# Attention scores and maxima in four column groups, with a rearranged front, in a fused layernorm, attention and expert kernel

**Profiler page.** One profiled execution on the slowest core, in us unless ns is written; L12 is line 12 of the kernel. 1 busy time (PEld: TensorE's weight loads), 2 busy tenths in 40 slices (PEclk: granted clock), 3 DMA queues, 4 the chain that ended last, 5 costly groups with the idle time before them and its releaser, 6 DMA issues.

```text
span 1217.9 us, 15337 instructions
## 1 busy us (share of the span) xinstructions
PE 1159.4 (95%) x5916; PEld 489.8 (40%) x5916; DVE 818.7 (67%) x1173; ACT 682.7 (56%) x1257; POOL 193.8 (16%) x144
## 2 busy tenths in 40 slices
PE   5999779999999999999999999999999999999998
PEld 5753336666666522232233322223322223422323
DVE  6479723333343788888877888887788888688812
ACT  4665331111111377776765767766576776567785
POOL 2525643444432200010000001000001000000000
PEclk9999989999999999999999999999999999999999
DMA  6744694777331103223031350330404213011001
GB/s 223 196 136 146 204 269 109 161 161 156 105 100 18 18 1 53 36 53 53 9 45 23 66 88 1 52 53 2 87 2 87 41 13 54 1 36 36 1 2 35
DMA packets 69032, 89.25 MB, mean 73 GB/s; under 512 B 9760, under 2 KB 52256, under 8 KB 68832
## 3 DMA queue, kind: packets, MB, share of 16 engines
q1 hardware_dynamic: 61584, 75.37, 28.1%
q0 software_dynamic: 7376, 12.92, 4.8%
HBM read 58.34 MB, written 29.52 MB: 72 GB/s over the span
## 4 chain that ended last, share of the span: by engine, by line
PE 82%; DVE 11%; ACT 2%; issue 1%; DMA 1%; POOL 1%; SPq 1%; ACTq 0%; DVEq 0%; POOLq 0%
PE PS L1447 19%; PE PS L1338 18%; PE PS L1486 17%; PE PS L1408 9%; PE PS L1424 8%; DVE marks L1003 5%; PE PS L1224 2%; PE PS L1379 2%; ACT expP L777 2%; PE PS L1344 1%; PE PS L1396 1%; DVE arena L853 1%; DVE arena L982 1%; DMA qkbuf<-qk 1%; PE PS L1206 1%
## 5 line engine op out<-in xcount | busy, mean ns | idle before, releaser
L1003 DVE TENSOR_REDUCE marks<-PS 128x1 f32<-128x1024 f32 x512 | 605.0, 1219 | 193.5 <-PE PS L1338 102.6
L777 ACT ACTIVATE expP<-PS 128x512 f32<-128x512 f32 x1024 | 531.6, 602 | 257.7 <-PE PS L1486 255.6
L1447 PE MATMUL PS<-expP,Vg 128*17 128x512 f32 x2048 | 269.5, 598 | 1.0 <-ACT expP L777 0.6
L1338 PE MATMUL PS<-arena 96*128 96x512 bf16 x512 | 153.7, 381 | 6.2 <-DVE marks L1003 6.2
L1486 PE MATMUL PS<-qkbuf 99*128 99x512 bf16 x512 | 157.3, 381 | 1.0 <-ACT expP L777 1.0
L1486 PE MATMUL PS<-arena 99*128 99x512 bf16 x512 | 155.2, 381 | 2.2 <-ACT expP L777 2.2
L750 ACT ACTIVATE arena<-PS,arena 128x512 f32<-128x512 f32 x64 | 44.0, 687 | 191.1 <-PE PS L1408 191.1
L1338 PE MATMUL PS<-qkbuf 96*128 96x512 bf16 x448 | 134.5, 381 | 7.8 <-DVE marks L1003 5.7
L1408 PE MATMUL PS<-arena,expP 128*128 128x512 f32 x256 | 121.8, 598 | 0.0
L1424 PE MATMUL PS<-expP,arena 128*128 128x256 f32 x512 | 114.2, 379 | 0.0
L537 POOL COPY Vg<-V 128x544 f32<-128x544 f32 x16 | 10.7, 712 | 643.9 <-PE PS L1447 643.9
(11 more groups left out here) (183 smaller groups left out, 798.0 us busy)
## 6 DMA issues: line engine op xcount, KB each, us to landing
expP<-fc SPq DMA_DIRECT2D x16, 1024.0 KB
qkbuf<-qk SPq DMA_DIRECT2D x96, 128.0 KB, 5.6
arena<-qk SPq DMA_DIRECT2D x96, 128.0 KB, 5.8
qk<-arena SPq DMA_DIRECT2D x16, 384.0 KB, 3.6
qk<-arena SPq DMA_DIRECT2D x16, 336.0 KB, 2.9
qkbuf<-x SPq DMA_DIRECT2D x8, 512.0 KB, 8.8
table<-qkbuf POOLq DMA_DIRECT2D x8, 512.0 KB, 7.5
acc<-expP SPq DMA_DIRECT2D x8, 512.0 KB, 3.0
```

Source lines behind the costliest of these rows:

```text
L777: nc.scalar.activation(expP[:, p % RING * PAIRS_KT + i // G4, i % G4, :], PS[:, score_bank(g, tile, last), :], ACT.Exp, scale=SCALE).then_ ...
L1003: return nc.vector.tensor_reduce(nmax[:, which, n], PS[:, bank:bank + 2, :].rearrange("p b k -> p (b k)"), AX.X, ALU.max, negate=True)
L1338: ins = mm(PS[:, bank + half, :], q[:, j, qt * P:(qt + 1) * P], k[:, j, half * 512:(half + 1) * 512], start=True, stop=True)
L1447: ins = mm(PS[LO * j:LO * j + VW, PVB, :], Vg[:, g % 2, kt, j, :], expP[:, p % RING * PAIRS_KT + i // G4, j, :], start=kt == 0, stop=kt == ...
```

**Timings so far.**

- median of 3 runs: 1219.45 us (1219.16 to 1223.66)
- profiled execution: 1219.8 us, span 1217.9 us, 15337 instructions
- PE busy: 1159.4 us (95%), 5916 matmul instructions
- weight loads busy: 489.8 us (40%)
- DVE busy: 818.7 us (67%)
- ACT busy: 682.7 us (56%)
- POOL busy: 193.8 us (16%)
- granted PE clock: full in all slices of the page

**Reference program.**

```python
xn = layernorm(x)
# attention, 16 heads of 16, query and key are sums of a plain and a rotated projection
query, key, value = heads(...), heads(...), heads(...)
attn = softmax(einsum('bhqd,bhkd->bhqk', query, key) / scale)
attention = einsum('bhqk,bhkd->bhqd', attn, value) @ Wo + bo
# experts: each of 8 experts takes the 512 tokens with its highest scores
vals, idx = top_k(((tanh(xn @ gate_w.T) + 1) / 2).T, 512)
y = layernorm(xn[idx], gamma, beta)
o = (gelu(y @ fc1.T + b1) @ fc2.T + b2) * vals
ffn = xn.at[idx].add(o)
return x + attention + ffn
```

**Modification.** Scores and maxima of the attention stage are issued by a new helper `in_groups`: four matmuls of 32 stationary columns each, which go to the four groups of 32 PSUM partitions, in the place of one matmul of 128 columns. The maxima within the experts (`first_max`, and the uses within the last expert, for which `n` is None) stay full-width. Around it, parts of the front are rearranged: SP loads `folds` and `cols` first; DVE sums the weights first and copies the products before the statistics of the fourth chunk; PE folds first, and makes the first value tile before the third chunk's turn; the table of tile numbers becomes a bfloat16 table `tiles`, written by POOL into a buffer that is free until the attention; the operation that made `token` goes, and PE adds a second product with weights of 128 (`fold_tiles`) in its place; the remainders of that stretch, three of POOL's `third_parts`, the second gather and the load of the first expert's weights move. Expert 0 has its maxima in fc2, and the normalisation of expert 1's rows ahead of them; all turns of rows move from the second to the third quarter of fc2.

```diff
-FIXED = 3 * P + LO + 1 + E // 2 + LO
+FIXED = 3 * P + LO + 1 + E // 2 + 2 * LO
...
+             P * (i[:, None] // (E // 2) == np.arange(LO)[None, :])]
...
+        tiles = Vg[:, :, :, :, :].rearrange("p a k h d -> p (a k h d)")[:, 0:NT * HI * E // 4].bitcast(BF16).rearrange("p (t n) -> p t n", t=NT)
...
@@ SP
+            sp.dma_start(raw[:, 0:8 * D + 5 * P], folds).then_inc(s["raw_in"], 16)
+            sp.dma_start(col[:, :], cols).then_inc(s["raw_in"], 16)
             load_x(0)
             sp.dma_start(consts[:, 0:FIXED], const[:, 0:FIXED]).then_inc(s["const_in"], 16)
-            load_x(1)
-            load_x(2)
-            sp.dma_start(raw[:, 0:8 * D + 5 * P], folds).then_inc(s["raw_in"], 16)
-            sp.dma_start(col[:, :], cols).then_inc(s["raw_in"], 16)
-            load_x(3)
+            for c in range(1, 4):
+                load_x(c)
...
-            sp.wait_ge(s["tok_ready"], 1)
+            store_parts(10)
+            sp.wait_ge(s["got_in0"], 64)
             load_expert(0, 0)
-            for k in range(10, 12):
-                store_parts(k)
+            store_parts(11)
             store_h0(0)
@@ POOL
-            for k in range(11):
+            nc.gpsimd.tensor_copy(tiles[:, :, :], ramp[:, 0:NT].unsqueeze(2).broadcast_to([P, NT, HI * E // 2])).then_inc(s["tiles_done"], 1)
+            for k in range(8):
+                third_parts(k)
+            pool.wait_ge(s["hi_done_oh"], 2)
+            for k in range(8, 11):
                 third_parts(k)
...
             head_low(0)
+            gather(1)
             third_parts(13)
...
             third_parts(15)
-            gather(1)
@@ ACT
             normalise_high(0)
+            act.wait_ge(s["folded"], 3)
+            nc.scalar.activation(w_q[:, :, :].rearrange("p k d -> p (k d)"), PS[:, 4, :], ACT.Copy).then_inc(s["w_done"], 1)
+            nc.scalar.activation(w_v[:, :, :].rearrange("p k d -> p (k d)"), PS[:, 6, :], ACT.Copy).then_inc(s["w_done"], 1)
             normalise_high(1)
...
@@ DVE
+            sum_weights()
             statistics(0)
...
             normalise_low(1)
-            sum_weights()
+            fold_weights()
             statistics(3)
...
             remainders(8)
+            remainders(9)
...
-            remainders(9)
             dve.wait_ge(s["oh_done"], 1)
+            dve.wait_ge(s["tiles_done"], 1)
...
-                                        in1=ramp[:, 0:NT].unsqueeze(2).broadcast_to([P, NT, HI * E // 2]), op=ALU.mult).then_inc(s["hi_done_oh"], 1)
+                                        in1=tiles[:, :, :], op=ALU.mult).then_inc(s["hi_done_oh"], 1)
             remainders(10)
+            dve.wait_ge(s["tok_ready"], 1)
+            nc.vector.tensor_tensor(out=tok, in0=PS[:, 2, 0:E * 2 * HI].rearrange("p (h w e) -> p h w e", h=2, e=E // 2),
+                                    in1=own_expert.unsqueeze(1).unsqueeze(1).broadcast_to([P, 2, 2 * HI, E // 2]), op=ALU.mult).then_inc(s["tok_done"], 1)
             remainders(11)
-            dve.wait_ge(s["tok_ready"], 1)
...
-            nc.vector.scalar_tensor_tensor(out=token, in0=tok[:, :, HI:2 * HI, :], scalar=float(P), in1=tok[:, :, 0:HI, :],
-                                           op0=ALU.mult, op1=ALU.add).then_inc(s["tok_done"], 1)
...
             remainders(12)
+            remainders(13)
             norm_rows(0, 0, 0)
-            remainders(13)
...
+                if e == 0:
+                    norm_rows(1, 0, 1)
                 for i in range(PER_EXPERT):
+                    if e == 0 and i == 2:
+                        yT_out(1)
...
-                if more:
+                if e > 0 and more:
@@ PE
+            fold()
+            pe.wait_ge(s["const_in"], 16)
             turn_xn(0)
             turn_xn(1)
-            fold()
+            value_tile(0)
             turn_xn(2)
             turn_xn(3)
-            value_tile(0)
...
-                    last = mm(PS[LO * q:LO * (q + 1), 2, half * 16:half * 16 + 16], fold_experts,
-                              token[:, half, 4 * q:4 * q + 4, :].rearrange("p l e -> p (l e)"), start=True, stop=True)
+                    for w, weights in enumerate((fold_experts, fold_tiles)):
+                        last = mm(PS[LO * q:LO * (q + 1), 2, half * 16:half * 16 + 16], weights,
+                                  tok[:, half, w * HI + 4 * q:w * HI + 4 * q + 4, :].rearrange("p l e -> p (l e)"), start=w == 0, stop=w == 1)
...
+            def in_groups(bank, rows, at, moving):
+
+                for q in range(4):
+                    part = slice(32 * q, 32 * (q + 1))
+                    ins = mm(PS[part, bank, :], rows[:, at + part.start:at + part.stop], moving, start=True, stop=True)
+                return ins
+
...
-                        ins = mm(PS[:, bank + half, :], q[:, j, qt * P:(qt + 1) * P], k[:, j, half * 512:(half + 1) * 512], start=True, stop=True)
+                        moving = k[:, j, half * 512:(half + 1) * 512]
+                        if n is None:
+                            ins = mm(PS[:, bank + half, :], q[:, j, qt * P:(qt + 1) * P], moving, start=True, stop=True)
+                        else:
+                            ins = in_groups(bank + half, q[:, j, :], qt * P, moving)
...
-                    first_max(h, cc, f // 2, f % 2)
+                    if e > 0:
+                        first_max(h, cc, f // 2, f % 2)
...
-                    if more and sl == 1:
+                    if more and sl == 2:
...
+                        i, at_place = divmod(sl * (FF // P) + f - 9, 5)
+                        if e == 0 and at_place == 0 and 0 <= i < PER_EXPERT:
+                            for half in range(2):
+                                first_max(h, cc, i, half)
+
-                        k, at_place = divmod(sl * (FF // P) + f - 1, 3)
+                        k, at_place = divmod(sl * (FF // P) + f - 4, 3)
...
-                            mm(PS[:, score_bank(g, tile, last), :], qkb[g][0:AUG, 1, j, kt * P:(kt + 1) * P],
-                               qkb[g][0:AUG, 0, j, half * 512:(half + 1) * 512], start=True, stop=True).then_inc(s["sc_ready"], 1)
+                            in_groups(score_bank(g, tile, last), qkb[g][0:AUG, 1, j, :], kt * P,
+                                      qkb[g][0:AUG, 0, j, half * 512:(half + 1) * 512]).then_inc(s["sc_ready"], 1)
```

More of the change, by code:

```diff
@@ L66, in constants @@
     parts = [np.eye(P), same, same & (i[:, None] < i[None, :]), np.tile(np.arange(LO), (P, 1)), i[:, None],
-             i[:, None] % (E // 2) == np.arange(E // 2)[None, :], i[:, None] // (E // 2) == np.arange(LO)[None, :]]
+             i[:, None] % (E // 2) == np.arange(E // 2)[None, :], i[:, None] // (E // 2) == np.arange(LO)[None, :],
+             P * (i[:, None] // (E // 2) == np.arange(LO)[None, :])]
     tables = [np.concatenate([np.tile(t[:, j % 2 * CH:(j % 2 + 1) * CH], (2, 1)) for j in range(4)]) for t in rope_tables()]
@@ L151, in program @@
         own_expert = consts[:, 3 * P + LO + 1:3 * P + LO + 1 + E // 2]
-        fold_experts = consts[:, FIXED - LO:FIXED]
+        fold_experts, fold_tiles = consts[:, FIXED - 2 * LO:FIXED - LO], consts[:, FIXED - LO:FIXED]
         rope_own, rope_other = (consts[:, FIXED + n * CH:FIXED + (n + 1) * CH] for n in range(2))
@@ L683, in _ @@
             normalise_high(3)
-            act.wait_ge(s["folded"], 3)
-            nc.scalar.activation(w_q[:, :, :].rearrange("p k d -> p (k d)"), PS[:, 4, :], ACT.Copy).then_inc(s["w_done"], 1)
-            nc.scalar.activation(w_v[:, :, :].rearrange("p k d -> p (k d)"), PS[:, 6, :], ACT.Copy).then_inc(s["w_done"], 1)
             copy_xnT(2)
@@ L899, in _ @@
             normalise_low(3)
-            fold_weights()
             statistics(5)
@@ L1065, in expert @@
                 chain.start(2 * e + done)
+                if e == 0:
+                    norm_rows(1, 0, 1)
                 for i in range(PER_EXPERT):
+                    if e == 0 and i == 2:
+                        yT_out(1)
                     dve.wait_ge(s["side_ready"], e * PER_EXPERT + i + 1)
                     max_into(0, bass.ds(e * PER_EXPERT + i, 1), 6).then_inc(s["side_done"], 1)
-                if more:
+                if e > 0 and more:
                     norm_rows(e + 1, h + cc, 1 - cc)
                     yT_out(e + 1)
-                else:
+                if not more:
                     run_side(lead_uses, MAXES, lead_bank, NG - 1, None)
@@ L1121, in _ @@
             mm = nc.tensor.matmul
-            pe.wait_ge(s["const_in"], 16)
             def turn_xn(c):
```

5 lines of the change are left out of this document (1 added, 4 removed).

**After the run.** Run time went down by 4.5%.

The changed kernel takes 1167.31 us (median of 4 runs, 1166.21 to 1168.31), the kernel before 1221.56 on the same chip (4 runs, 1219.16 to 1223.76): a ratio of 0.9553, 95% interval 0.9536 to 0.9571. Its profiled span is 1165.4 us for 1217.9, 52.5 less. Predicted were 1170 and a range of 1150 to 1210.

A forecast was written before the change was run, and what follows sets the result against it. PE was taken as the bound, each of 256 attention passes losing 0.22 us at switches between full width and column groups. 1219.8 less 38 (attention) and 12 (front) gave 1169.8, said as 1170; range 1150 to 1210.

The forecast's parts named there:

- the two losses: Attention pass: 0.11 us each where PE goes from full width to column groups and back; both should go.
- ACT's wait: Attention pass: late next, 1.13 us from first to fourth score, making a pass 2.67 and the gain 0.21.
- the three rivals: Only the front gains (1208, 12%); PE cannot feed pairs (1304, 13%); the switch is not the width (1314, 3%).
- Which passes gain: Attention: 12 usual passes of a group save 0.21 each, transposes 0, last two passes 0.2 together; 38 us in all.
- The unknown of the column rounds: Attention: whether bf16 rounds of four lose 0.03 us each; taken as following without a gap, bounds 0 and 56.
- The second rival: Attention: PE cannot feed pairs of load and matmul fast enough; 82 ns a pair, pass 3.28, kernel 1304; 13%.
- The front: Ahead of the attention: four parts (folding, list of tokens, expert 0, remainders) gain 12 us, bounds 4 and 18.
- The start: Front: folding of weights first on PE, its transfer first on SP; gain 2 us, bounds -2 and 4.
- The list: List of tokens: cheaper multiplications, remainders moved, an operation gone; 3.4 us off the index's 133.41, bounds 1.36 and 7.
- The step to fc1: Between gathered rows and the head's rotation: one pair of remainders leaves, gain 1.3 us.
- Expert 0: First maximum, waiting 6.17 us for queries and keys, moves into the second half; gain 5.3 us.
- the queue: SP: first expert's weights load only once rows landed, the store behind them waits; unpriced, bounds -6 to 4.

**Why the prediction was right, and where it was not.**

- *A pass.* Predicted 2.67, measured 2.67; the two losses were the change of width, and ACT's wait was next, as said. None of the three rivals took place as priced.
- *Which passes gain.* With transposes 0.05 for the predicted 0; the pair with three maxima 0.17 for 0.2; the group 2.73 for 2.7; a group with outputs 2.10 for 1.9; the group before the last 2.6 for 2; the last, with the end, 0.5 for 0. Against it stand the 2.0 us of PE's stops between instructions, which the prediction did not have. 37.5 for 38: without the stops it would be 39.5, so a part of the nearness is luck.
- *The unknown of the column rounds.* The value taken, rounds that follow without a gap, held: loads stand under the round before.
- *The second rival* put its price on the pace of pairs. By the 81 ns of the Trainium skill, "TensorE: Matmul & The Clock Gate", section "Back-to-back issue gap", which are for 128 moving columns, it would have been slower; the traces have 67 ns in the changed kernel and 37 with the pairs doubled, with 512 and 256 columns moving in four groups at once. What does seem to grow with the instructions is their loading.
- *The front* came to 15.0 for 12, by terms that miss on both sides. The start: 2 was taken; at the same clock it is 2.5, in this profile -1.5. The list: 4.2 for 3.4; the two multiplications fell from 7.0 us (121.12 to the next operation at 128.08) to 2.3, and behind the other changes there and PE's own matmuls 4.2 is left of it all. The index came at 130.7 and not by 130, as the start was later. The Trainium skill, "VectorE: DVE Perf Modes", section "The perf-mode tier table", has 1.22 for the 16-bit operation; 1.14 was measured. The step to fc1: 0.6 for 1.3; the turn of the rows came 0.9 us nearer to the list, and ACT waited 8.0 us for the store queued behind the weights' load. But this step takes 23.1 to 24.5 us in the kernels that share it, and 22.2 and 23.9 in the two with the old one, so no gain is shown there. Expert 0: 5.4 for 5.3, its third fc1 block 5.8 us behind its first. The bounds of the front's sum, 4 and 18, did not follow from its terms: with the start at -2, the list at 1.36, the queue at -6 and expert 0 at 5.3 the low one would be -1.3.
- *The step that was missing:* the turn of the rows in the third quarter of fc2 and the later lead uses. The prediction gave them nothing. The turn is worth 5.0 us in experts 2 to 5, as the run with it put back shows. The last expert has 1.2 less; that the lead uses give it is told by their place, as no run moved them alone. The trace of before had the rows for the turn, a wait of 1.00 to 1.06 us of PE for DVE in each of the four experts. The front's sum came so near by luck: 6.2 us that were not priced covered the 3.5 by which the start fell short of its 2.

The first of these waits in the kernel before, PE's timeline:

```profile
245.77 1.10 PE L1323 MATMUL PS<-consts,arena 128*128 128x128 f32 x8 [1.06 <-DVE arena L982]
```

The profile line of the changed kernel for the store that ACT waited for:

```profile
149.73 1.26 ACT L665 ACTIVATE arena<-PS,bias 128x512 bf16<-128x512 f32 x2 [8.01 <-DMA qk<-arena]
```

**What to carry to other kernels.**

Where narrow matmuls in column groups alternate with full-width ones, count the changes of width in a pass and price each, here at 0.10 to 0.12 us; cutting the wide ones into groups of the same width takes them all away, cutting only some makes more of them. Count the instructions too, and look for stops of PE without a semaphore behind bulk transfers. And read a change line by line against the list of waits: the turn of the rows, which was not priced, was worth more than the new start and the step to fc1, which were.

**What was not expected of the hardware.**

- Groups of 64 and of 32 columns side by side cost what full width and 32 do: 2.91 a pass for 2.88.
- Pairs of load and matmul in four groups go at 27 ns each within the rounds, and a pass with 72 of them is no longer than one with 40.
- With 154 packets of instructions PE stopped up to 3.4 us between two matmuls with no semaphore named, and had the half clock afterwards (1.00 to 0.50 between 452 and 458 us).
- GpSimd's subtraction took 8.75 us beside DVE's 16-bit operations, and 2.14 alone; DVE did not slow down. The Trainium skill, "SBUF — State Buffer", section "SBUF: two separate sides", has the two engines share a pair of ports that one of them holds for its whole instruction. The 32-bit rows agree: GpSimd's operation ended at 126.01, and DVE's multiplication 2.15 us behind it. In the 16-bit rows GpSimd ended 2.0 us behind the last of DVE's operations (125.34 to 127.34), but it had waited through 34 of them in a row (118.66 to 125.34), and not through one.
